# A recommendation tower: the first loads on two queues, two weight splits into other buffers, and the second top layer taken row by row

**Profile.** How to read it: one execution, slowest core, us unless ns; L and a number is a source line. 1 busy time by engine, 2 the same in 40 slices (tenths; PEclk the granted TensorE clock), 3 DMA queues, 4 the chain that set the end, 5 groups by cost and what they waited for, 6 DMA issues and landing times.

```text
span 2122.8 us, 26010 instructions
## 1 busy us (share of the span) xinstructions
PE 2065.5 (97%) x9184; PEld 927.3 (44%) x9184; DVE 1023.0 (48%) x1299; ACT 543.3 (26%) x642; POOL 638.8 (30%) x601
## 2 busy tenths in 40 slices
PE   8998999999999995999999999999999999999999
PEld 3443444444444442444444444444444444444444
DVE  7756756757566554457356544735652211212112
ACT  3643322313223221221132122213112121111122
POOL 0103322333223332554454254446431110201101
PEclk9999999999999997999999999999999999999999
DMA  8357576486575899786477468747956641815406
GB/s 342 112 157 200 189 237 186 151 247 192 181 207 173 255 200 284 135 177 128 129 162 162 92 156 142 153 111 168 231 166 224 110 103 31 161 40 99 112 20 109
DMA packets 417179, 341.42 MB, mean 161 GB/s; under 512 B 363560, under 2 KB 363944, under 8 KB 409148
## 3 DMA queue, kind: packets, MB, share of 16 engines
q1 hardware_dynamic: 333180, 169.43, 35.6%
q0 software_dynamic: 78336, 146.97, 23.9%
q10 hardware_dynamic: 5568, 23.76, 2.9%
HBM read 348.26 MB, written 50.43 MB: 188 GB/s over the span
## 4 chain that ended last, share of the span: by engine, by line
PE 64%; DMA 18%; DVE 10%; issue 6%; ACT 1%; POOL 1%; SPq 0%; POOLq 0%; DVEq 0%; ACTq 0%
PE mm L653 58%; DMA side<-in_table,stage 9%; DMA rows<-in_table,stage 5%; PE mm L667 4%; DVE piece L1170 3%; DMA Wt<-in_table,stage 2%; DVE part_max L1170 2%; DVE few L1170 1%; PE tl L759 1%; DVE X L1352 1%; DMA X<-in_w2ta 1%; DVE Hb L1306 1%; DMA X<-halves 0%; DMA Wt<-t_rows,stage 0%; SPq L337 0%
## 5 line engine op out<-in xcount | busy, mean ns | idle before, releaser
L653 PE MATMUL mm<-X,W 128*128 128x512 f16 x6144 | 1333.3, 380 | 32.1 <-DMA X<-Wt 22.6
L653 PEld LDWEIGHTS mm<-X,W 128*128 128x128 f16 x6144 | 600.8, 98 | 764.6 <-issue 34.2
L653 PE MATMUL mm<-W,Hb 128*128 128x512 f16 x1536 | 336.9, 381 | 11.4 <-DVE Hb L1306 11.0
L473 POOL DMA_INDIRECT rows<-in_table,stage x160 | 175.9, 1100 | 445.1 <-DVE X L1265 163.0
L653 PEld LDWEIGHTS mm<-W,Hb 128*128 128x128 f16 x1536 | 150.1, 98 | 197.0 <-DVE Hb L1306 14.4
L1306 DVE TENSOR_TENSOR Hb<-tmp,Hb 128x512 f16<-128x512 f32 x128 | 88.3, 691 | 305.4 <-ACT tmp L1012 283.9
L473 POOL DMA_INDIRECT side<-in_table,stage x128 | 148.8, 1162 | 222.3 <-DVE piece L1170 187.5
L653 PE MATMUL mm<-Hb,Fw 128*128 128x512 f16 x768 | 169.0, 379 | 0.0
L1170 DVE TENSOR_REDUCE piece<-side 128x1 f32<-128x1024 f32 x56 | 68.2, 1219 | 169.4 <-DMA side<-in_table,stage 169.2
L1323 DVE SCALAR_TENSOR_TENSOR Wt<-rows,few,Wt 128x1024 f32<-128x1024 f32 x80 | 102.7, 1284 | 92.9 <-DMA rows<-in_table,stage 89.5
L1323 DVE SCALAR_TENSOR_TENSOR Wt<-side,few,Wt 128x1024 f32<-128x1024 f32 x80 | 102.8, 1285 | 60.0 <-DMA side<-in_table,stage 49.8
(11 more groups left out here) (190 smaller groups left out, 1319.3 us busy)
## 6 DMA issues: line engine op xcount, KB each, us to landing
X<-in_pair_w SPq DMA_DIRECT2D x16, 1024.0 KB, 9.8
pair_split<-X SPq DMA_DIRECT2D x16, 1024.0 KB
t_rows<-acc ACTq DMA_DIRECT2D x32, 512.0 KB
W<-pair_split SPq DMA_DIRECT2D x16, 1024.0 KB, 7.9
W<-in_wn SPq DMA_DIRECT2D x2, 4096.0 KB, 19.8
Wt<-b_row POOLq DMA_DIRECT2D x16, 512.0 KB, 5.1
rem_split<-rows SPq DMA_DIRECT2D x12, 512.0 KB, 5.5
X<-in_w2ta SPq DMA_DIRECT2D x8, 512.0 KB, 13.5
```

What stands on the lines that cost most here:

```text
L473: return pool.indirect_dma_start(dst, None, source, bass.IndirectOffsetOnAxis(ap=index, axis=0), bounds_check=bound, oob_is_err=False)
L653: last = pe.matmul(bank, a(pa), b(pb), start=(n == 0), stop=(n == 3 * len(pairs) - 1 and not more))
```

**Starting point.**

| what | value |
|---|---|
| time, median of 3 runs | 2129.49 us (2128.04 to 2151.12) |
| profiled execution, its own time | 2124.56 us |
| its span | 2122.8 us |
| TensorE matmul busy | 2065.5 us (97%) |
| VectorE busy | 1023.0 us (48%) |
| ScalarE busy | 543.3 us (26%) |
| GpSimd busy | 638.8 us (30%) |
| mean granted TensorE clock | 0.992 |

**Reference program.**

```python
e = stack([tbl_f[ids[:, f]] for f in range(8)], axis=1)            # 2048 x 8 x 1024
t = tanh(relu(e[:, not_idx] @ Wn1 + bn1) @ Wn2 + bn2)
iv = e.at[:, not_idx].set(t)
def pair_fuse(pairs, W1, b1, W2, b2):
    v = concatenate([iv[:, pairs[:, 0]], iv[:, pairs[:, 1]]], -1)  # 2048 x pairs x 2048
    return relu(v @ W1 + b1) @ W2 + b2
z = (pair_fuse(and_pairs, ...).sum(1) + pair_fuse(or_pairs, ...).sum(1) + rest.sum(1)) / count
h = relu(concatenate([z, dense_ctx], 1) @ W_top1 + b_top1)          # 1040 -> 512
h = relu(h @ W_top2 + b_top2)                                       # 512 -> 256
y = h @ W_top3                                                      # 256 -> 1
```

**Patch.** Four edits. The small first loads and those of `wt1` move from SyncE's queue to ScalarE's. The output weights (`Wt`) and the folded OR weights (X slot 3) are no longer split in place through a copy in `rows` or `side`; their halves are written to `Hb` and to X slot 1. The output weights' splits stand between the folds on ScalarE and VectorE, and the clearing of the look buffers stands behind them; GpSimd's wait for all splits ahead of the looks is gone. The second top layer runs by rows `k` of its weights: rows 0, 1 and 2 behind groups 2, 4 and 6 of the first top layer of the same block, row 3 behind the first pair group of the next.

```diff
+        T_out = Hb[:, :, :, :].rearrange("p h k n -> p (h k n)").rearrange("p (s h n) -> p s h n", s=KT // 2, h=2)
+        Fo_out = X[:, 1, :, :, :].rearrange("p h k n -> p (h k n)").rearrange("p (s h n) -> p s h n", s=KT // 2, h=2)
+        def apart(n):
+            if n < IN_FO:
+                s = n - IN_WT
+                return T_out[:, s, :, :], T32[:, 2 * s:2 * s + 2, :].rearrange("p k n -> p (k n)"), U_WT, 1
+            s = n - IN_FO
+            return Fo_out[:, s, :, :], Fo32[:, 2 * s:2 * s + 2, :].rearrange("p k n -> p (k n)"), U_FO, 5
...
# SyncE
-            sp.dma_start(cst[:, :], consts).then_inc(consts_in, 16)
...
-                if n == 0:
-                    for q in range(KT // 2):
-                        sp.dma_start(T32[:, 2 * q:2 * q + 2, :]...)
...
-            sp.dma_start(wt_split, Wt[:, :]).then_inc(wt_out, 16)
+            sp.dma_start(wt_split, Hb[:, :, :, :].rearrange("p h k n -> p (h k n)")).then_inc(wt_out, 16)
             sp.wait_ge(lo_done, IN_ALL)
-            sp.dma_start(fo_split, X[:, 3, :, :, :]...).then_inc(fo_out, 16)
+            sp.dma_start(fo_split, X[:, 1, :, :, :]...).then_inc(fo_out, 16)
...
# GpSimd
-                    if j == 0:
-                        hold(lo_done, IN_ALL)
...
# TensorE
-            def second_layer(i):
-                pe.wait_ge(y_ready, i)
+            def second_layer(k, i, off):
+                if k == 0:
+                    pe.wait_ge(y_ready, i + off)
+                pe.wait_ge(h1_ready, i * MT1 + ((off - 1) * MT1 + k + 1))
                 for m in range(MT2):
-                    for k in range(MT1):
-                        if m == 0:
-                            pe.wait_ge(h1_ready, i * MT1 + (k + 1 - MT1))
-                        last = pe.matmul(tl[:, m, :], wt2s[:, k, m * P:(m + 1) * P], acc[:, k, :],
-                                         start=(k == 0), stop=(k == MT1 - 1))
-                    last.then_inc(tl_full, 1)
+                    last = pe.matmul(tl[:, m, :], wt2s[:, k, m * P:(m + 1) * P], acc[:, k, :],
+                                     start=(k == 0), stop=(k == MT1 - 1))
+                    if k == MT1 - 1:
+                        last.then_inc(tl_full, 1)
...
                     if not first and m == 0:
-                        second_layer(i)
+                        second_layer(MT1 - 1, i, 0)
...
                         top_group(n % RING, m, weights, x, or_split if n == 1 else None, more).then_inc(mm_full, 1)
+                        if m and q == 0:
+                            second_layer(m - 1, i, 1)
...
-            second_layer(BLOCKS)
+            second_layer(MT1 - 1, BLOCKS, 0)
             third_layer(BLOCKS)
...
# ScalarE
+            for q in range(KT // 2):
+                act.dma_start(T32[:, 2 * q:2 * q + 2, :]...).then_inc(wt_in[q], 16)
+                if q == 0:
+                    act.dma_start(cst[:, :], consts).then_inc(consts_in, 16)
+                    act.dma_start(ids_f.bitcast(i32), ids).then_inc(ints_in, 16)
+                    act.dma_start(fields_f.bitcast(i32), fields.partition_broadcast(P)).then_inc(ints_in, 16)
...
+                else:
+                    dst, src, scale, ready = apart(n)
+                    act.wait_ge(scaled, ready)
+                    A(dst[:, 0, :], src, ACT.Copy, scale=up[:, scale:scale + 1]).then_inc(hi_done, 1)
...
-            folds(KT + 2, G_FOLD)
-            splits(IN_WT, IN_ALL)
+            folds(KT + 2, KT + 6)
+            splits(IN_WT, IN_FO)
+            folds(KT + 6, G_FOLD)
+            splits(IN_FO, IN_ALL)
+            act.wait_ge(wt_out, 16)
...
# VectorE
+            def lo_apart(n):
+                dst, src, scale, _ = apart(n)
+                dve.wait_ge(hi_done, n + 1)
+                V.scalar_tensor_tensor(out=dst[:, 1, :], in0=src, scalar=col(up, scale), in1=dst[:, 0, :],
+                                       op0=ALU.mult, op1=ALU.subtract).then_inc(lo_done, 1)
             for n in range(KT):
+                if n == 6:
+                    for q in range(IN_WT, IN_FO):
+                        lo_apart(q)
...
+                    dve.sem_inc(seen_done, 1)
...
-            for n in range(KT // 2):
-                lo_in_place(IN_WT + n, Ts[:, n, :, :])
-            for n in range(KT // 2):
-                lo_in_place(IN_FO + n, Fos[:, n, :, :])
...
+            for n in range(IN_FO, IN_ALL):
+                lo_apart(n)
             dve.wait_ge(bn2_in, 16)
-            dve.sem_inc(seen_done, 1)
```

More of the change, by code:

```diff
@@ L208, in build @@
         Fo32 = as_rows(3).rearrange("p (k n) -> p k n", k=KT)
-        Fos = X[:, 3, :, :, :].rearrange("p h k n -> p (h k n)").rearrange("p (s h n) -> p s h n", s=KT // 2, h=2)
+        T_out = Hb[:, :, :, :].rearrange("p h k n -> p (h k n)").rearrange("p (s h n) -> p s h n", s=KT // 2, h=2)
[6 more added lines that the diff above has]
+            return Fo_out[:, s, :, :], Fo32[:, 2 * s:2 * s + 2, :].rearrange("p k n -> p (k n)"), U_FO, 5
         rem_area = as_rows(3).rearrange("p (s n) -> p s n", n=H)
@@ L307, in turn @@
                                        source).then_inc(done, 16)
-            sp.dma_start(cst[:, :], consts).then_inc(consts_in, 16)
-            sp.dma_start(ids_f.bitcast(i32), ids).then_inc(ints_in, 16)
-            sp.dma_start(fields_f.bitcast(i32),
-                         fields.partition_broadcast(P)).then_inc(ints_in, 16)
             for n in range(G_FOLD):
@@ L341, in _ @@
             sp.wait_ge(lo_done, IN_WT + KT // 2)
-            sp.dma_start(wt_split, Wt[:, :]).then_inc(wt_out, 16)
+            sp.dma_start(wt_split, Hb[:, :, :, :].rearrange("p h k n -> p (h k n)")).then_inc(wt_out, 16)
             sp.wait_ge(lo_done, IN_ALL)
-            sp.dma_start(fo_split, X[:, 3, :, :, :].rearrange("p h k n -> p (h k n)")).then_inc(fo_out, 16)
+            sp.dma_start(fo_split, X[:, 1, :, :, :].rearrange("p h k n -> p (h k n)")).then_inc(fo_out, 16)
             sp.wait_ge(fo_out, 16)
@@ L823, in after @@
                 act.sem_inc(act_holds, 1)
+            for q in range(KT // 2):
+                act.dma_start(T32[:, 2 * q:2 * q + 2, :].rearrange("p k n -> p (k n)"),
+                              wt1[:, 2 * q * M1:(2 * q + 2) * M1]).then_inc(wt_in[q], 16)
+                if q == 0:
+                    act.dma_start(cst[:, :], consts).then_inc(consts_in, 16)
+                    act.dma_start(ids_f.bitcast(i32), ids).then_inc(ints_in, 16)
+                    act.dma_start(fields_f.bitcast(i32), fields.partition_broadcast(P)).then_inc(ints_in, 16)
+            act.dma_start(small[:, :], smalls).then_inc(smalls_in, 16)
+            act.dma_start(dense_all, dense_t[0:D, :].rearrange("d (a n) -> (d a) n", a=P // D)).then_inc(more_in[0], 16)
+            act.dma_start(wt1d_all, wt1d[0:D, :].rearrange("d (a n) -> (d a) n", a=P // D)).then_inc(more_in[1], 16)
             def fold_out(n):
@@ L843, in slice_of @@
                         (U_N1 if n < KT else U_N2), (1 if n < KT else 2)
-                src, c, base, ready = ((Fs, U_FA, IN_FA, 3) if n < IN_WT else
-                                       (Ts, U_WT, IN_WT, 1) if n < IN_FO else (Fos, U_FO, IN_FO, 5))
-                v = src[:, n - base, :, :]
+                v, c, ready = Fs[:, n - IN_FA, :, :], U_FA, 3
                 return v[:, 0, :], v.rearrange("p h n -> p (h n)").bitcast(fp32), c, ready
             def split(n):
-                hi, whole, scale, ready = slice_of(n)
-                split_in_place(n, hi, whole, scale, ready)
+                if n < IN_WT:
+                    hi, whole, scale, ready = slice_of(n)
+                    split_in_place(n, hi, whole, scale, ready)
+                else:
+                    dst, src, scale, ready = apart(n)
+                    act.wait_ge(scaled, ready)
+                    A(dst[:, 0, :], src, ACT.Copy, scale=up[:, scale:scale + 1]).then_inc(hi_done, 1)
             def splits(a, b):
@@ L1279, in _ @@
                 lo_in_place(IN_FA + n, Fs[:, n, :, :])
-            for n in range(KT):
+            def lo_apart(n):
[3 more added lines that the diff above has]
+                                       op0=ALU.mult, op1=ALU.subtract).then_inc(lo_done, 1)
+            for n in range(KT):
+                if n == 6:
+                    for q in range(IN_WT, IN_FO):
+                        lo_apart(q)
+                    dve.wait_ge(lo_done, IN_FO)
+                    for v in seen:
+                        step(V.memset(v, 0.0))
+                    step(V.memset(field_run[:, :], 1.0))
+                    step(V.memset(col(part_max, X_PREV), 1.0))
+                    dve.sem_inc(seen_done, 1)
                 dve.wait_ge(act_freed, KT + n + 1)
```

**After the run.** The edit cost 2.3% of the run time.

The changed kernel took 2183.39 us (median of 4 runs, 2179.15 to 2197.17) against 2129.72 us for the kernel before in the same comparison: 53.7 us more, a ratio of 1.0233 with a 95% interval of 1.018 to 1.0286. The forecast was 2150 us, 2138 to 2158: the direction was right, the size was not. Executions more than 1.5% above the fastest of their kernel are left out of all ratios but not of the medians, so the two differ a little.

A forecast was written before the change was run, and what follows sets the result against it. The prediction took TensorE, busy for 97% of the span, as the bound. Its terms, 29.6 + 1.6 - 8.1 - 1.5 = 21.6 us more, took 2129.5 to about 2150 us, between 2138 and 2158.

The forecast's parts named there:

- The forecast for the OR stage: OR blocks: waits for h1 of 7.4 us in each of four, 29.6 us, plus 1.6 us at the end.
- 5.6 us for row 0 and 1.8 for row 1: Each OR block: TensorE stalls 5.6 us for h1 row 0 behind group 2, then 1.8 us more for row 1.
- The wait for the last row: Program's end: TensorE waits about 1.6 us for row 3, counted as 1.6 us on.
- 8.1 us of VectorE's lateness in the first NOT block: First NOT block: three TensorE waits for VectorE's low halves of Hb, 3.11 + 3.56 + 1.46 us, all taken off.
- the term of the start: Program's start: loads on two queues bring the first matmul forward, later folds wait for weights; 1.5 us off.

The follow-up runs named there:

- second profile of the changed kernel: The changed kernel run again without any edit: 2180.2 us against 2136.09 for the kernel before, ratio 1.0206; its profiled span was 2164.6 us.
- Another kernel whose NOT stage is unchanged: Kernel before with only the second top layer by rows, rows 0 and 1 behind group 6, 2 and 3 in the next block: 2141.23 us against 2136.09.

**Why the prediction was right in direction and wrong in size.**

**The main cause: the second top layer asks for its input too early.** The prediction said that doing it row by row inside the block saves TensorE no work and makes it wait for ScalarE's relu of `acc` row 0, which stands behind two gathered rows that ScalarE must split first. That held. With this part alone the kernel took 2166.89 us against 2140.06, its OR stage 571.4 us against 537.2, and 22.0 us of that growth are waits for these relus. With row 0 asked for four groups of the first top layer later and row 1 two groups later, the OR stage was 537.5 us and the ratio to the kernel before 1.0002 (0.9965 to 1.004). The forecast for the OR stage was 31.2 us; the changed kernel showed 30.8 and 33.1 in two profiles.

**That total is right partly by luck.** The prediction made it of waits alone, 31.2 us. The measured waits for these relus were 20.0 us in the first profile of the changed kernel and 22.9 in the second. Most of the rest is TensorE's lower clock behind a wait, which the prediction left out: the matmuls right behind the four waits for row 0 took 9.4 us more than at full clock in the first profile. In the second block, for which the prediction had 5.6 us for row 0 and 1.8 for row 1, the wait for row 0 was 4.91 us and there was none for row 1. The four fp32 matmuls behind the wait took 3.79 us instead of 1.88, at a granted clock of 0.50, the 1.2 GHz level, and the next 24 fp16 matmuls 6.58 us instead of 5.34. The Trainium skill ("TensorE: Matmul & The Clock Gate", section "What's actually happening") says that the clock has only these two levels and falls to the lower one when the engine idles; the trace agrees, with 1.00 ahead of the wait and 0.50 behind it. Together that makes 8.1 us where the prediction had 7.4. The four blocks grew by 4.7, 8.2, 7.5 and 10.4 us, the last with the program's end. The wait for the last row, 1.69 us, was forecast as 1.6.

**The splits: right.** The forecast took off the 8.1 us of VectorE's lateness in the first NOT block. With the splits alone those waits are gone, the NOT stage is 10.3 us shorter (6.2 in the second profile of the changed kernel), and the ratio is 0.9924 (0.9874 to 0.9975).

**The step that failed: "the first loads on two queues should bring the first matmul forward ... 1.5 us off".** It brought the first matmul forward by 1.9 us, and then cost 14 to 15 us. With the loads alone the folds ended at 136.3 us instead of 122.4. The prediction saw that the queues share the DMA engines, but not that the one queue had kept the critical loads ahead of the large one. Before, the output weights (`Wt`) and the small inputs were issued ahead of 4 MB of NOT weights in one queue, and `Wt` landed in 6.3 us in the median. In the changed kernel those 4 MB are issued at 1.67 us on the other queue, beside `Wt` and the small inputs; `Wt` landed in 19.5 us, the field indices in 17.7 instead of 2.9. TensorE stood still for 12.5 us and then came back at half clock: 0.51 on average from 18 to 27 us. In the changed kernel the folds ended at 137.1 and 136.1 us; holding back the 4 MB until `Wt` was there cut the wait to 0.42 us and brought the folds' end to 125.0 us.

The Trainium skill ("DMA: Bandwidth & Descriptors", section "Queues, rings and completion order") says that a DMA engine takes turns between queues by whole packets. The trace agrees: in the first 12 us one queue passed 368 packets and the other 328, but 3.67 MB against 0.57 MB, and from 6 to 18 us it was 310 against 309, but 4.81 MB against 0.08 MB. By that rule, small rows lose to long ones when they are put on separate queues.

**The sum, done again.** By stages, in us: 31 to 33 for the OR stage, 14 to 15 for the start, 6 to 10 off for the NOT stage: 35 to 42 more. The forecast had 21.6; the term of the start alone, 1.5 off instead of 14 on, is most of the rest. A second comparison gave 44.1 us more in medians (2180.2 against 2136.09, ratio 1.0206, 1.0141 to 1.0271), the first 53.7 (1.018 to 1.0286, so 38 us at least). The sum lies in the second interval and at the lower edge of the first. By whole times the three parts alone, at ratios of 1.0144, 1.0056 and 0.9924, add up to only 1.2%, some 26 us. Their intervals together are nearly as wide as that, so these times neither confirm the stage sum nor rule out a cost that the parts have only together.

**What stays open.** The first profile of the changed kernel has 20.2 us of TensorE waiting behind one gathered row in the NOT stage, and an AND stage 14 us longer. The second profile of the same kernel has neither. Another kernel whose NOT stage is unchanged had such a wait of 10.9 us. So they look like chance waits and no part of the mechanism, as far as two profiles can tell. Why a gather sometimes takes 34 us instead of 4 was not found (the DMA transposes in flight beside it were slow too), nor whether the change makes such waits more frequent.

**What to carry to other kernels.**

Before work is moved forward in an in-order engine, look up when its input is ready, and what the producer's program order puts ahead of it: here a relu of 0.8 us waited behind gathers, and the consumer paid about 8 us per block for having been moved, while it could gain nothing. Here the loads that stood first on one queue landed first, and that order was worth more than a shorter issue time: when a second queue is opened, hold the large transfer behind the small ones that start the pipeline. And judge a bundle of edits by stage: here a part worth 10 us was hidden under two that cost 45.

**What the runs showed of the hardware that was not expected.**

- Two queues shared the DMA engines evenly by packets (368 to 328) and 6 to 1 by bytes, because the packets of one were 10 KB on average and of the other 1.7 KB. From 6 to 18 us it was 310 to 309 packets, and 4.81 MB to 0.08. A 4 KB load of indices took 17.7 us to land instead of 2.9.
- A wait of 4.91 us cost TensorE 8.1 us: the four fp32 matmuls behind it took 3.79 us at a granted clock of 0.50, against 1.88 us at 1.00, and the 24 fp16 matmuls after them 6.58 us against 5.34. After a wait of only 1.92 us in the second profile the four fp32 matmuls took 3.68 us, at a mean of 0.53.
- A single indirect gather of one row per partition took 33.8 us once, and 4.4 us the next time. The DMA transposes in flight in that stretch took 29.7 us in the median, against 9.1 in another execution. Meanwhile the DMA engines were counted as fully busy (a share of 1.30) and moved little (83 GB/s):

```profile
300.00:310.00 10.00, 0.00 (x0) 0.00 (x0) 0.00 (x0) 0.00 (x0) 0.00 (x0) 0.50 1.30 83
```
